# Four early attention tiles in three half-precision terms, with their low parts on GpSimd

## What was changed

For early tiles 12 to 15, ScalarE writes the exponential twice, first in half precision (`early_hi`), then in float32 (`early_p`). GpSimd subtracts the one from the other (`early_lo`), and TensorE forms the product with the values from three half-precision terms in place of one float32 term: 12 matrix products for a tile in place of 4 in the source. TensorE now waits for the low part of such a tile. The slots of the early ring move from the bytes of `p_lo` to those of the last two slots of `p32`, and the new high and low parts lie in the last two slots of `p_hi` and `p_lo`. So the main stage's wait for the end of all early tiles moves from GpSimd's first low part to ScalarE's third unit and GpSimd's third.

```diff
+EARLY_SPLIT = 12
...
-        early_p = pool32[:, 6144:8192].rearrange("p (r n) -> p r n", r=EARLY_RING)
+        early_p = pool32[:, 2048:4096].rearrange("p (r n) -> p r n", r=EARLY_RING)
+        early_hi = pool32[:, 5120:6144].bitcast(F16).rearrange("p (r n) -> p r n", r=EARLY_RING)
+        early_lo = pool32[:, 7168:8192].bitcast(F16).rearrange("p (r n) -> p r n", r=EARLY_RING)
...
-                pe.wait_ge(early_exp, kt + 1)
+                if kt < EARLY_SPLIT:
+                    pe.wait_ge(early_exp, kt + 1)
+                else:
+                    pe.wait_ge(early_low, kt - EARLY_SPLIT + 1)
                 for t in range(TPC):
-                    last = mm(acc_tile(0, t), early_p[:, kt % EARLY_RING, t * P:(t + 1) * P], full_values(kt),
-                              start=(kt == 0 and t == 0), stop=(kt == EARLY_TILES - 1), skip_group_check=True)
+                    acc, r, cols = acc_tile(0, t), kt % EARLY_RING, slice(t * P, (t + 1) * P)
+                    if kt < EARLY_SPLIT:
+                        last = mm(acc, early_p[:, r, cols], full_values(kt),
+                                  start=(kt == 0 and t == 0), stop=False, skip_group_check=True)
+                    else:
+                        mm(acc, early_hi[:, r, cols], vs[:, kt, 0:PD + 1], start=False, stop=False, skip_group_check=True)
+                        mm(acc[:, 0:PD], early_hi[:, r, cols], vs[:, kt, VLO:VP], start=False, stop=False,
+                           skip_group_check=True)
+                        last = mm(acc, early_lo[:, r, cols], vs[:, kt, 0:PD + 1], start=False,
+                                  stop=(kt == EARLY_TILES - 1), skip_group_check=True)
                 last.then_inc(early_summed, 1)
...
                 if kt >= EARLY_RING:
                     act.wait_ge(early_summed, kt - EARLY_RING + 1)
+                if kt >= EARLY_SPLIT:
+                    act.activation(early_hi[:, kt % EARLY_RING, :], ps[:, EARLY_BANKS[kt % 2], :], ACT.Exp,
+                                   scale=SCALE).then_inc(early_high, 1)
                 act.activation(early_p[:, kt % EARLY_RING, :], ps[:, EARLY_BANKS[kt % 2], :], ACT.Exp,
                                scale=SCALE).then_inc(early_exp, 1)
...
                 act.wait_ge(st_ready, n + 1)
+                if n == RING // 2:
+                    act.wait_ge(early_summed, EARLY_TILES)
...
+            def early_low_part(kt):
+
+                r = kt % EARLY_RING
+                g.wait_ge(early_high, kt - EARLY_SPLIT + 1)
+                g.wait_ge(early_exp, kt + 1)
+                g.tensor_tensor(early_lo[:, r, :], early_p[:, r, :], early_hi[:, r, :], ALU.subtract).then_inc(early_low, 1)
...
-                if n == 0:
+                if n == RING // 2:
                     g.wait_ge(early_summed, EARLY_TILES)
...
             low_v(7)
+            for kt in range(EARLY_SPLIT, EARLY_TILES):
+                early_low_part(kt)
             low_skip(0)
```

More of the change, by code:

```diff
@@ L402, in build @@
         early_exp = sem("early_exp")
+        early_high = sem("early_high")
+        early_low = sem("early_low")
         early_summed = sem("early_summed")
```

## The program it belongs to

```python
# x: (4, 384, 64, 64); attention on the first 96 channels, N = 4096 positions, QK = 16
qkv = _bn(einsum('oc,bchw->bohw', w_qkv, layernorm(x_attn)))      # q 16, k 16, v 96 channels
attn = softmax(einsum('bcn,bcm->bnm', q, k) * 16 ** -0.5, axis=-1)
out = einsum('bcn,bmn->bcm', v, attn)
y = _bn(einsum('oc,bchw->bohw', w_proj, relu(concat([out, x_skip], axis=1))))
x = x + y
t = t + gelu(layernorm(t) @ kron(c_fc_1, c_fc_2).T) @ kron(c_proj_1, c_proj_2).T   # t: x as tokens
```

## The kernel as it stood

| | before |
|---|---|
| median of 3 runs | 262.72 us (262.48 to 263.27) |
| profiled execution | 264.16 us |
| its slowest core (core 4), span | 262.4 us |
| spans of the 8 cores | 258.1 to 262.4 us |
| PE busy | 232.8 us (89%) |
| DVE busy | 200.1 us (76%) |
| ACT busy | 189.6 us (72%) |
| POOL busy | 174.9 us (67%) |
| granted TensorE clock, mean of core 4 | 0.998 |

### Profiler output for the unedited kernel

How to read it: one execution, slowest core, us unless ns; L and a number is a source line. 1 busy time by engine, 2 the same in 40 slices (tenths; PEclk the granted TensorE clock), 3 DMA queues, 4 the chain that set the end, 5 groups by cost and what they waited for, 6 DMA issues and landing times.

```text
span 262.4 us, 5940 instructions; the slowest of 8 cores (258.1 to 262.4 us)
## 1 busy us (share of the span) xinstructions
PE 232.8 (89%) x2240; PEld 162.7 (62%) x2240; DVE 200.1 (76%) x540; ACT 189.6 (72%) x298; POOL 174.9 (67%) x148
## 2 busy tenths in 40 slices
PE   1539897999979999999999999999999999999772
PEld 0427455788846677678776777788789554442230
DVE  3769887959899979878788888777458898999102
ACT  2066761666879788989999898999855686667850
POOL 1154957755069879997989879899967001292892
PEclk9999999999999999999999999999999999999999
DMA  5999999200000000340000700007003300003036
GB/s 130 226 280 271 268 202 174 38 0 2 0 0 2 2 0 5 50 75 0 2 0 7 118 0 2 2 4 121 2 2 61 63 0 0 2 1 120 2 120 240
DMA packets 13678, 17.03 MB, mean 65 GB/s; under 512 B 3441, under 2 KB 12786, under 8 KB 13650
## 3 DMA queue, kind: packets, MB, share of 16 engines
q1 hardware_dynamic: 11392, 13.44, 20.9%
q0 software_dynamic: 2112, 3.15, 7.4%
q10 hardware_dynamic: 146, 0.07, 0.1%
HBM read 10.36 MB, written 3.15 MB: 51 GB/s over the span
## 4 chain that ended last, share of the span: by engine, by line
PE 71%; DVE 13%; DMA 5%; issue 3%; SPq 3%; ACT 2%; POOL 1%; DVEq 0%; ACTq 0%; POOLq 0%
PE ps L627 9%; PE ps L734 8%; PE ps L572 7%; PE ps L657 6%; PE ps L662 6%; PE ps L660 6%; PE ps L664 6%; DMA wide<-in_x 5%; PE ps L611 5%; PE ps L768 3%; PE ps L583 3%; PE ps L759 3%; DVE mxp L1312 2%; PE ps L545 2%; PE ps L602 2%
## 5 line engine op out<-in xcount | busy, mean ns | idle before, releaser
L1651 POOL TENSOR_TENSOR pool<-pool 128x1024 f16<-128x1024 f32 x46 | 100.1, 2202 | 14.7 <-ACT pool L1001 14.4
L1307 DVE TENSOR_REDUCE mxp<-ps 128x1 f32<-128x512 f32 x96 | 64.5, 690 | 11.3 <-PE ps L572 9.4
L1001 ACT ACTIVATE pool<-ps 128x1024 f32<-128x1024 f32 x56 | 56.9, 1030 | 1.7 <-PE ps L627 1.7
L997 ACT ACTIVATE pool<-ps 128x1024 f16<-128x1024 f32 x46 | 47.4, 1029 | 12.9 <-PE ps L627 12.9
L660 PE MATMUL ps<-vs,pool 128*128 128x97 f16 x368 | 52.8, 206 | 0.4 <-DVEq L1236 0.4
L662 PE MATMUL ps<-vs,pool 128*128 128x96 f16 x368 | 52.7, 207 | 0.0
L664 PE MATMUL ps<-vs,pool 128*128 128x97 f16 x368 | 52.6, 206 | 0.0
L1039 ACT ACTIVATE pool<-ps,gelu_scale 128x512 f32<-128x512 f32 x48 | 30.9, 692 | 13.5 <-PE ps L759 13.5
L662 PEld LDWEIGHTS ps<-vs,pool 128*128 128x128 f16 x368 | 35.8, 97 | 6.8
L660 PEld LDWEIGHTS ps<-vs,pool 128*128 128x128 f16 x368 | 35.5, 97 | 5.8 <-issue 0.9
L572 PE MATMUL ps<-ks,qs 96*128 96x512 bf16 x96 | 36.5, 382 | 0.9 <-DVE mxp L1307 0.8
(11 more groups left out here) (181 smaller groups left out, 466.1 us busy)
## 6 DMA issues: line engine op xcount, KB each, us to landing
xtok<-in_xtok SPq DMA_DIRECT2D x7, 768.0 KB, 14.4
xtok<-shift_row POOLq DMA_DIRECT2D x4, 768.0 KB, 6.7
wide<-in_x SPq DMA_DIRECT2D x8, 192.0 KB, 14.0
out<-xtok SPq DMA_DIRECT2D x2, 768.0 KB, 3.8
out<-xtok SPq DMA_DIRECT2D x3, 384.0 KB, 3.1
xtok<-in_xtok SPq DMA_DIRECT2D x4, 192.0 KB, 4.4
wp_raw<-in_w_proj_t SPq DMA_DIRECT2D x1, 576.0 KB, 8.6
fc_raw<-in_fc_t SPq DMA_DIRECT2D x3, 192.0 KB, 9.6
```

Of the source, the lines that this page charges most:

```text
L997: act.activation(p_hi[:, i % RING, :].rearrange("p (h n) -> p h n", h=KPU), scores, ACT.Exp, scale=SCALE).then_inc(high_act, 1)
L1001: act.activation(p32[:, i % RING, :].rearrange("p (h n) -> p h n", h=KPU), scores, ACT.Exp, scale=SCALE).then_inc(exp_done, 1)
L1307: v.tensor_reduce(mxp[:, t, c:c + 1], ps[:, MAX_BANKS[n % 2], :], AX.X, ALU.max).then_inc(mx_free, 1)
L1651: g.tensor_tensor(p_lo[:, i % RING, :], p32[:, i % RING, :], p_hi[:, i % RING, :], ALU.subtract).then_inc(low_pool, 1)
```

## A guess before measuring

The prediction took TensorE's chain to the row transposes that open the main stage as the bound, nearly every engine being busy behind it. It summed 262.72 + 0.8 = 263.5 us, range 262.5 to 264.6.

## Timing with the edit

Run time went up by 1.2%.

The changed kernel takes 266.22 us (median of 4 runs, 263.91 to 267.25) against 262.75 us (262.48 to 263.27) of the kernel before in the same comparison: a ratio of 1.0118, with a 95% interval from 1.0064 to 1.0173. The forecast was 263.5 us, with a range that ended at 264.6.

What follows compares the result with a forecast made beforehand.

Steps and rivals of the forecast that it cites:

- The latency chain through ScalarE, GpSimd and TensorE: End of set-up: TensorE waits about 1.0 us for low part 12; row transposes start near 73.9 us against 73.00.
- The saving of a tile: Early tiles 12 to 15 on TensorE: twelve half-precision products take 0.53 us against 0.87 in float32, saving 0.34 us each.
- GpSimd has room.: GpSimd, idle 9.56 us before its skip low part, can take four added subtractions of about 1.10 us each.
- The main stage should start 0.8 to 0.9 us late and give little back.: Start of the main stage: later row transposes delay everything behind them, adding 0.8 us to 262.72 us.
- The way to the other side: First stage absorbs the delay, TensorE keeps four savings of 0.34 us, 1.4 in all: 261.4 us; chance of faster 0.13.
- The moved wait for the end of the early tiles frees nothing.: Main stage: no gain from moving this wait, as GpSimd's first low part followed ScalarE's exponential, not the early tiles.

## Review

### Why the prediction was wrong

The main cause of the slowdown beyond the forecast is a wait between two engines that the change does not touch directly. Early tiles 12 to 15 now have a second exponential each on ScalarE and a subtraction each on GpSimd, which gives the low part. This work pushes GpSimd's subtraction of the skip channels back by 1.4 us, measured from the start of ScalarE's second skip ReLU, the last of its instructions there that the change does not reach (the subtraction ended 7.9 us behind it before, and 9.3 after). VectorE's multiplication of the shift row, 128x384 in float32 and 0.56 us when alone, did not end until that subtraction had: it took 1.68 us before the change and 2.3 after. Behind it stand VectorE's maxima, and behind those TensorE's next products, which now waited 1.53 us in place of 0.57. ScalarE then ran dry for 0.49 us ahead of the third unit (a unit is two key tiles of the main stage). Behind TensorE's wait its clock fell to 0.50 of full speed on 5 of 8 cores.

The parts, as tails from that ReLU to the end of a core's span:

| | mean tail, us | difference |
|---|---|---|
| before | 195.11 | |
| change, skip subtraction left out (base with it left out: 195.14) | 195.91 | +0.77 over its base: later low parts and row transposes |
| change, clock not fallen | 196.44 | +0.53: VectorE blocked by GpSimd |
| change, clock fallen (5 of 8 cores) | 197.87 | +1.43: TensorE at 1.2 GHz after the gap |

On a core whose clock fell, the block and the clock behind it make 1.96 of 2.76 us. The first two parts are split by leaving out the skip subtraction. Taken the other way, with the subtraction in place and TensorE back on float32 products without its waits for low parts, the tail was 1.1 us longer than before the change; so either part hides some of the other. That run had only one wait above 0.6 us in this stretch on TensorE, of 1.72 us, and the clock fell on 6 of 8 cores. With the skip subtraction left out, TensorE's two waits for low parts stayed (0.72 and 0.79 us), the wait of 1.53 us went down to 0.17 (a later one, for ScalarE, was 1.02), and no clock fell in this stretch. So in this stretch the fall follows the block and not the waits for low parts.

Point by point:

- **The latency chain through ScalarE, GpSimd and TensorE.** Right, and well sized. The prediction had the row transposes that open the main stage start 0.9 us late and 0.8 to 0.9 us lost; in TensorE's timeline they started 0.82 us late (6.57 us behind the ReLU against 5.75), and with the skip subtraction left out the whole change cost 0.77 us of tail. One term was too large: TensorE stood still for 0.72 us ahead of tile 12, and not for about 1.0.
- **The saving of a tile.** The prediction gave 0.34 us for each tile on TensorE. The twelve half-precision products of a tile did take 0.54 us in place of 0.87 (70.40 to 70.94 us on core 6 of the changed kernel). But with the float32 products put back and the work of ScalarE and GpSimd kept, the tail was 196.2 us against 196.4: the three-term form with its waits is 0.2 us the worse, so no saving reached the end.
- **"GpSimd has room."** This step failed. The room, 9.56 us idle, lay ahead of the skip subtraction, and the new work reached into it only as fast as ScalarE fed it: the last low part ended 7.0 us behind the ReLU, where the skip subtraction had started 5.5 us behind it before. The prediction asked whether GpSimd was free, and not what its next instruction, now later, would collide with. The multiplication of 1.68 us beside one of the same shape with 0.56 us stood in the trace before.
- **"The main stage should start 0.8 to 0.9 us late and give little back."** It started as late as forecast, but then 0.53 us more of tail were lost by the blocked multiplication, and the clock's part on top. The sum had no term for either. The granted clock of the slowest core was 0.998 before, and the prediction itself had TensorE stand still for about 1.0 us; that was a reason to ask what the clock would do. By an estimate, 262.75 + 1.33 = 264.1 us would be the time without the fall, inside the range. Filling TensorE's gaps with products that nobody reads gave 264.25 us, against 263.15 us of the kernel before in that comparison, and kept all 8 cores at full clock there.
- **The way to the other side,** that later stages absorb the delay and the time is 261.4 us: no run shows any of it.
- **The moved wait for the end of the early tiles frees nothing.** Right, and it costs nothing either: with the skip subtraction left out, ScalarE's third unit followed its second after 1.90 us as before, with that wait in place.

The Trainium skill, "SBUF — State Buffer", section "Summary: rules for kernel authors", says that when a VectorE instruction has two inputs in SBUF while a GpSimd instruction reads SBUF, the one that comes second is blocked until the first is done. Where GpSimd began first, the trace agrees: VectorE's instruction took 0.56 us with the GpSimd subtraction away and 1.68 to 2.61 us with it there, ending 0.42 us behind it in three kernels (the one before, the changed one, and the one with the float32 products put back). Where VectorE began first, the measurement differs: both instructions took longer, 0.78 us in place of 0.56 and 2.68 in place of 2.37.

The Trainium skill, "TensorE: Matmul & The Clock Gate", section "What's actually happening", says that TensorE's clock is throttled by default and that activity releases it. The trace agrees: after 0.90 and 1.36 us of work in two stretches of 2 us the granted clock went to 0.50, and with products that nobody reads in the gaps it stayed at 1.00.

Still open: how often the fall strikes in the executions that were timed but not profiled, and so how much of the 3.5 us between the medians is the clock and how much the spread of four runs. The profiled executions account for 1.3 us on the cores whose clock held and 2.8 us on those that fell. Why it fell on five cores and not on the other three, with the same waits, is open too. A fall came without so long a wait too: with VectorE's two shift instructions moved into the main stage of the kernel before, the clock fell on five cores at 106 to 114 us, and on core 4 no single wait of TensorE in the 6 us before was over 0.66 us.

### What to carry to other kernels

When work is put on an idle helper engine, follow what stood behind it in that engine's queue. Here the later GpSimd subtraction overlapped a VectorE multiplication of two SBUF operands for longer, and 1.68 us became 2.3. The sign stood in the trace before: an instruction that took three times as long as its neighbour of the same shape. And price a gap on TensorE twice, once for its length and once for the clock that may fall behind it, 1.43 us here. To see such parts, measure a tail from a fixed instruction to the end of each core: here the tails of the cores of one kernel with the same course of the clock agreed within 0.5 us, while their spans lay 4.3 us apart before the change and 5.3 after.

### What the hardware showed unexpectedly

The blocking works both ways. Where VectorE's 0.56 us instruction began first, it took 0.78 us and GpSimd's subtraction 2.68 us in place of 2.37; where the skip subtraction began first, VectorE's took 1.68 to 2.61 us. Moving the multiplication and the subtraction behind it into the main stage of the kernel before did not free them: there they took 0.73 and 2.37 us beside GpSimd's low parts, and the tail was 2.0 us longer (197.08 against 195.11 us on undisturbed cores). How much of the 2.0 us is theirs was not measured.

Adding 13 matrix products whose results nobody reads made the tail 1.4 to 1.7 us shorter than that of the cores whose clock had fallen (197.7 to 198.1 us without, a mean of 196.37 with them).
